# Moving V's transposes ahead of a round's projections, and reordering the first bodies of a pipelined transformer block

## What was changed

V's projection vT runs a round earlier (two rounds before its use, as q and k do), and its transposes (vback) run first in a round, right behind the contexts, instead of between the two pairs' transposed probabilities. There are two lists left; the last job of the second stands between the second pair's transposed probabilities and the next scores, and all others of it stand before. Rounds 0 and 1 of body 0 and round 0 of body 1 are "early": ScalarE takes a weight piece ahead of the contexts' high parts, and the first exp ahead of the dense evacuations. VectorE's splits of weight pieces and the sums move accordingly, in round 2 of body 0 TensorE does an output product ahead of the front's transposes (xf), and in body 1 the transposes xb go from round 0 to round 1. The work itself is the same. The core of the diff:

```diff
-    v, vback = two("vT", m + 1), two("vback", m + 1)
+    v, vback = two("vT", m + 2), two("vback", m + 1)
+    xb = both("xb", k, 0, 1)
     if r == 0:
-        parts = (qk0 + both("aback", k, 0, 1) + qk1 + v + both("down", k - 1, 0), vback + both("down", k - 1, 1),
-                 both("xb", k, 0, 1) + both("yback", k - 1, 0, 1))
+        parts = (vback + both("aback", k, 0, 1) + qk0 + qk1 + v + both("down", k - 1, 0, 1),
+                 (xb if k else []) + both("yback", k - 1, 0, 1))
+    elif r == 1 and k == 0:
+        parts = (vback + qk0 + xb + qk1 + both("logit", k, 0) + up[0] + up[1] + v, up[2])
     elif r == 1:
-        parts = (qk0 + both("logit", k, 0) + up[0] + qk1 + up[1] + v, vback + up[2][:1], up[2][1:])
+        parts = (vback + qk0 + both("logit", k, 0) + up[0] + qk1 + up[1] + v, up[2])
+    elif r == 2 and k < 0:
+        parts = (vback + both("woa", a, 0) + xf + both("woa", a, 1), qk0 + qk1 + v)
     elif r == 2 and b < LAST:
-        parts = (v + wT + up[3] + xf + both("woa", a, 0), qk0 + vback, qk1 + both("woa", a, 1))
+        parts = (vback + wT + up[3] + xf + both("woa", a, 0), qk0 + qk1 + v + (both("woa", a, 1) if tok else []))
     elif r == 2:
-        parts = (v + wT + up[3] + both("woa", a, 0, 1), vback, [])
+        parts = (vback + wT + up[3] + both("woa", a, 0), both("woa", a, 1))
     elif b < 0:
-        parts = (qk0 + v + qk1 + tok, vback, [])
+        parts = (two("vT", m + 1) + qk0 + vback + qk1 + v + tok, [])
     else:
-        parts = (qk0 + tok + v + qk1, vback + both("wob", a, 0), both("wob", a, 1))
+        parts = (vback + qk0 + tok + qk1 + v + ([] if tok or b == LAST else both("woa", a, 1)), both("wob", a, 0, 1))
+    if b < 0 and r == 2:
+        parts = (qk0 + qk1, [])
...
-EXP_BEHIND = {False: (("k", 1), ("k", 1), ("vT", 1), ("vT", 0)), True: (("k", 1), ("v", 0), ("u", 1), ("vT", 0))}
+EXP_BEHIND = {False: (("k", 1), ("k", 1), ("woa", 0), ("k", 1)), True: (("k", 1), ("v", 0), ("u", 1), ("k", 1))}
...
                     if ahead:
                         probs_transposed(ahead[0])
-                    for j in between:
+                    for j in between[:-1]:
                         dense(*j)
                     if ahead:
                         probs_transposed(ahead[1])
-                    for j in behind:
+                    for j in between[-1:]:
                         dense(*j)
...
+                    early = b == 0 and r < 2 or (b, r) == (1, 0)
+                    if early:
+                        piece(split[0])
                     for p in pairs_of(m):
                         context_high_part(p)
...
-                    if ahead and r == 2:
+                    if early:
                         exp(ahead[0])
...
                     if back and r == 3:
                         low_part(b - 1, 0)
-                        low_part(b - 1, 1)
                     if ahead:
                         normal_probs(ahead[1])
+                    if back and r == 3:
+                        low_part(b - 1, 1)
```

More of the change, by code:

```diff
@@ L704, in _ @@
                     m = ROUNDS * b + r
-                    first, between, behind = round_jobs(b, r)
+                    first, between = round_jobs(b, r)
                     ahead = pairs_of(m + 1)
@@ L871, in _ @@
                         piece(split[0])
-                    if ahead and r == 2:
+                    if early:
                         exp(ahead[0])
-                    if front and r == 2:
-                        rows_front(b + 1, b + 2)
                     for kind, g, i in first:
                         dense(kind, g, i)
-                        if ahead and r != 2 and (kind, i % 2) == ("k", 0):
+                        place = kind, i % 2
+                        if ahead and not early and place == (("vback", 1) if r == 2 else ("k", 0)):
                             exp(ahead[0])
-                        if back and r == 3 and (kind, i % 2) == ("k", 0):
-                            high_part(b - 1, 0)
-                            high_part(b - 1, 1)
[L883 to L887, removed]
+                            if front and r == 2:
+                                rows_front(b + 1, b + 2)
+                        if b < 0 and place == ("vback", 1):
+                            piece(split[0])
+                        if ahead and place == (("k", 0) if early else EXP_BEHIND[back][r]):
+                            exp(ahead[1])
+                            if split and (early or b < 0):
+                                piece(split[1])
+                            elif split:
+                                piece(split[0])
+                            if back and r == 3:
+                                high_part(b - 1, 0)
+                        if back and r == 3 and place == ("vT", 1):
+                            high_part(b - 1, 1)
+                    if b >= 2 and r == 0:
                         rows_back(b - 1, (0, 1)).then_inc(ln_out["back"], 1)
@@ L898, in _ @@
                         probs_moved(ahead[0])
-                    for j in between:
+                    for j in between[:-1]:
                         dense(*j)
-                    if b >= 0:
+                    if b >= 0 and not early:
                         for i in split[1:]:
@@ L905, in _ @@
                         probs_moved(ahead[1])
-                    for j in behind:
+                    for j in between[-1:]:
                         dense(*j)
-                    if b < 0:
+                    if b < 0 and r == 2:
                         piece(split[1])
+                    if b == 1 and r == 0:
+                        rows_back(b - 1, (0, 1)).then_inc(ln_out["back"], 1)
                     if r == 0 and FIRST_SPLIT <= b + 3 < XTILES:
@@ L1250, in _ @@
                         scores_biased(ahead[0])
+                    if b < 0 and r == 3:
+                        piece(split[0] - 1)
                     for p in now:
@@ L1257, in _ @@
                         scores_biased(ahead[1])
-                    if r == 0:
+                    if r == 0 and b < 2:
+                        keys_summed(ahead[0])
                         if back:
@@ L1261, in _ @@
                             dense("aback", b - 1, 1)
-                        keys_summed(ahead[0])
+                        else:
+                            piece(split[0])
+                        keys_summed(ahead[1])
                         if back:
                             back_stats(b - 1)
-                        keys_summed(ahead[1])
-                        for i in split[:1]:
-                            piece(i)
+                            piece(split[0])
+                        piece(split[1])
                         if back:
@@ L1270, in _ @@
                             rows_back(b - 1, 2).then_inc(ln_out["back"], 1)
+                    elif r == 0:
+                        dense("aback", b - 1, 0)
+                        dense("aback", b - 1, 1)
+                        keys_summed(ahead[0])
+                        back_stats(b - 1)
+                        keys_summed(ahead[1])
+                        shift_of("back", b - 1)
+                        rows_back(b - 1, 2).then_inc(ln_out["back"], 1)
+                        dense("xb", b - 1, 0)
+                        dense("xb", b - 1, 1)
+                        dense("yback", b - 2, 0)
+                        dense("yback", b - 2, 1)
+                    if r == 1:
+                        if b == 1:
                             dense("xb", b - 1, 0)
                             dense("xb", b - 1, 1)
[L1273 to L1278, removed]
+                            keys_summed(ahead[0])
                         if back:
@@ L1281, in _ @@
                             dense("u", b - 1, 0)
-                        keys_summed(ahead[0])
+                        if b != 1:
+                            keys_summed(ahead[0])
+                        if b == 0:
+                            piece(split[0])
                         if back:
@@ L1285, in _ @@
                         keys_summed(ahead[1])
-                        for i in split[:1]:
-                            piece(i)
+                        if b > 0:
+                            for i in split[:1]:
+                                piece(i)
                         if back:
@@ L1314, in _ @@
                             lo_part(x_parts[1][:], xt[0][:], x_parts[0][:]).then_inc(x_split, 1)
-                        for i in split[1:]:
-                            piece(i)
+                        if b >= 0:
+                            for i in split[1:]:
+                                piece(i)
                     if r == 3:
@@ L1320, in _ @@
                         mixes = 0 <= b - 1 < LAST
+                        if b < 0:
+                            piece(split[0])
+                        if tile and b >= 0:
+                            dense("tok", b + 3, 0)
                         if mixes:
```

(5 more changed lines are left out.)

## The program it belongs to

```python
h = tok_ref(x, W, b, cls_token, pos_embedding, gamma, beta)   # patches @ W + b, class token, positions, layer norm
h = concatenate([h, txt], axis=1)                             # (32, 69, 256)
n = layernorm(h)
q, k, v = n @ Wq, n @ Wk, n @ Wv                              # 16 heads of 64
probs = softmax(einsum('bqhd,bkhd->bhqk', q, k) / 8 + position_bias)
h = h + einsum('bhqk,bkhd->bqhd', probs, v).reshape(32, 69, 1024) @ Wo
n = layernorm(h)
w, topi = top 2 of n @ gate_w, softmax over the two
s = silu(einsum('bnd,edr->bner', n, Wu)) * einsum('bnd,edr->bner', n, Wv)
h = h + sum over the two of w * (s @ Wo_expert)
```

## The kernel as it stood

| | |
|---|---|
| time, median of 3 runs | 523.3 us |
| profiled execution | 526.89 us, its span 525.2 us |
| mean granted TensorE clock | 0.973 |
| TensorE (PE) busy | 497.3 us, 95% |
| VectorE busy | 367.5 us, 70% |
| ScalarE busy | 292.4 us, 56% |
| GpSimd busy | 230.3 us, 44% |
| chain that ended last | PE 52%, VectorE 17%, issue 10%, GpSimd 10%, ScalarE 8% |

### One profiled run, no edit

One profiled execution on the slowest core, in us unless ns is written; L12 is line 12 of the kernel. 1 busy time (PEld: TensorE's weight loads), 2 busy tenths in 40 slices (PEclk: granted clock), 3 DMA queues, 4 the chain that ended last, 5 costly groups with the idle time before them and its releaser, 6 DMA issues.

```text
span 525.2 us, 13792 instructions
## 1 busy us (share of the span) xinstructions
PE 497.3 (95%) x5488; PEld 475.3 (90%) x5488; DVE 367.5 (70%) x813; ACT 292.4 (56%) x704; POOL 230.3 (44%) x240
## 2 busy tenths in 40 slices
PE   7897979989999999999999999999999999899995
PEld 6787869979989999999999999999999999899985
DVE  3756465857579695878678695878687794578573
ACT  3365555545655765466655665566655565566632
POOL 3334343333546254634555354534555353434422
PEclk9998799968999999999999999999999999899999
DMA  7533111300201102101201102101200101001100
GB/s 242 159 116 114 41 41 31 99 27 2 55 1 52 36 21 55 44 12 53 55 1 51 44 15 54 51 10 49 55 1 11 56 11 37 1 7 40 46 22 23
DMA packets 17005, 24.16 MB, mean 46 GB/s; under 512 B 1715, under 2 KB 13326, under 8 KB 16910
## 3 DMA queue, kind: packets, MB, share of 16 engines
q1 hardware_dynamic: 16696, 22.82, 15.4%
q10 hardware_dynamic: 246, 0.46, 0.2%
HBM read 19.74 MB, written 4.58 MB: 46 GB/s over the span
## 4 chain that ended last, share of the span: by engine, by line
PE 52%; DVE 17%; issue 10%; POOL 10%; ACT 8%; DMA 1%; DVEq 0%; ACTq 0%; POOLq 0%
PE psD L466 12%; PE psD L468 10%; PE psD L467 10%; PE psP L588 4%; PE psD L606 4%; PE psP L595 4%; PE psD L516 3%; DVE act_f L980 3%; POOL prob L1387 3%; POOL act_f L1372 3%; POOL prob L1381 3%; DVE prob L1173 2%; DVE mx L1178 2%; DVE sm L1187 1%; DVE ctxT_lo L925 1%
## 5 line engine op out<-in xcount | busy, mean ns | idle before, releaser
L1381 POOL TENSOR_TENSOR prob<-prob,mx 69x552 f32<-69x552 f32 x64 | 70.9, 1108 | 174.8 <-DVE mx L1178 174.8
L466 PE MATMUL psD<-XT_hi,Wqkv_hi 128*128 128x276 f32 x384 | 119.3, 311 | 4.2 <-DVE tokx L946 1.5
L468 PE MATMUL psD<-XT_hi,Wqkv_lo 128*128 128x276 f32 x384 | 113.1, 295 | 0.0
L467 PE MATMUL psD<-XT_lo,Wqkv_hi 128*128 128x276 f32 x384 | 112.3, 293 | 0.0
L1387 POOL TENSOR_TENSOR prob<-prob,rc 69x552 f32<-69x552 f32 x64 | 77.8, 1216 | 45.5 <-DVE rc L1189 45.4
L466 PEld LDWEIGHTS psD<-XT_hi,Wqkv_hi 128*128 128x128 f32 x384 | 74.1, 193 | 8.3 <-DVE tokx L946 2.6
L467 PEld LDWEIGHTS psD<-XT_lo,Wqkv_hi 128*128 128x128 f32 x384 | 74.1, 193 | 0.1
L468 PEld LDWEIGHTS psD<-XT_hi,Wqkv_lo 128*128 128x128 f32 x384 | 73.7, 192 | 0.0
L1173 DVE TENSOR_TENSOR prob<-psP,bias 69x552 f32<-69x552 f32 x64 | 46.2, 722 | 30.3 <-PE psP L588 30.1
L1187 DVE TENSOR_REDUCE sm<-prob 69x8 f32<-69x552 f32 x64 | 46.0, 718 | 21.5 <-ACT prob L786 21.5
L791 ACT CAST ctxT_hi<-psD 128x276 fp32r<-128x276 f32 x64 | 24.9, 390 | 57.1 <-PE psD L606 54.4
(11 more groups left out here) (221 smaller groups left out, 1181.4 us busy)
## 6 DMA issues: line engine op xcount, KB each, us to landing
gate_rows<-spread SPq DMA_DIRECT2D x14, 276.0 KB, 4.1
xt<-xp SPq DMA_DIRECT2D x9, 384.0 KB, 3.9
out<-gate_rows SPq DMA_DIRECT2D x7, 276.0 KB
stage<-wqkv SPq DMA_DIRECT2D x5, 384.0 KB, 4.3
h_res<-h SPq DMA_DIRECT2D x4, 276.0 KB
xt<-h SPq DMA_DIRECT2D x4, 276.0 KB
pos_rows<-posx SPq DMA_DIRECT2D x8, 128.0 KB, 3.9
text<-txt SPq DMA_DIRECT2D x8, 128.0 KB, 4.1
```

Source lines behind the costliest of these rows:

```text
L466: pe.matmul(out_ap, w[0], x[0], start=first, stop=False)
L467: pe.matmul(out_ap, w[0], x[1], start=False, stop=False)
L468: return pe.matmul(out_ap, w[1], x[0], start=False, stop=last)
L1381: pool.tensor_tensor(pr[:], pr[:], mx[m % 2][:].unsqueeze(2).to_broadcast((S, 2 * GB, S)), ALU.subtract).then_inc(shifted, 1)
```

## Measured

The edit cost 1.9% of the run time.

The changed kernel takes 532.76 us (median of four, 530.98 to 535.33) against 522.78 us before, a ratio of 1.0192 with a 95% interval of 1.0138 to 1.0245: slower by 10 us, where 513 us and a range of 504 to 521 us had been forecast. The profiled execution takes 533.47 us, its span 531.7 us, at a mean granted clock of 0.984. The execution that was profiled before the change (526.89 us, clock 0.973) is longer than most later runs of that kernel, which took 520 to 524 us at a clock of 0.978 to 0.986, so the two traces lie 6.5 us apart, not 10, and show more clock given back than the medians do.

The account below looks back on a forecast made before the run. The prediction took TensorE to bound the kernel. Gains of 5 (idle time) + 3 (clock) + 2 (steady bodies) = 10 us gave 523.3 - 10 = 513.3 us; it predicted 513.0 us, range 504.0 to 521.0.

Parts of the forecast that it names:

- First bodies: In the first bodies, TensorE's idle time and lowered clock were to give back 5 us and 3 us.
- the idle time: TensorE's idle time in the first bodies, 9.6 us, put down to the softmax chain; about half, 5 us, was to go.
- the three stretches that the forecast had named: Stretches of the first bodies where TensorE stood idle for 3.7, 4.0 and 1.9 us, at clocks of 0.96, 0.85 and 0.74.
- The clock's part: In the first bodies, a quarter to a half of the 11.9 us lost to low clock returns, 3 us likeliest.
- Steady bodies: In the steady bodies, waits of 5.1 us for emptied vT go, less new waits for probabilities and banks: 2 us net.
- The strongest way to the other side: New waits for probabilities and banks, about 1 us in each of eight bodies, longer low clock: about 527 us; slower had 0.10.

## Looking back

### Why the prediction was wrong

It forecast 513 us, 10 us faster; the kernel became 10 us slower. **The main cause: in a steady body the new order costs TensorE about 2.3 us, so that the body's period rises from 58.6 to 60.9 us.** About 1.5 us of it come from two V projections that left a stretch paced by VectorE, and 0.8 us from ScalarE's order. With V's projections put back into that stretch and ScalarE's rows moved ahead of an evacuation, the period was 58.50 us and the time 517.99 us, 0.9915 of the kernel before (0.9884 to 0.9946). That run projects part of V from the previous group's rows, so it is a measurement of time and not a kernel to keep.

**First bodies (8 us forecast: 5 of idle time, 3 of clock): right in direction; the idle time was over-sized.** The lists fill body 0 better. Up to the gates' transpose wT of body 1 the two profiled executions differ by 6.8 us: 2.7 us less idle time of TensorE, and 4.1 us less busy time with about as many matmuls, at a granted clock of 0.95 instead of 0.91. The idle time fell by half of what was forecast. In the three stretches that the forecast had named it fell from 9.6 to 4.4 us, but body 1 got a new gap: TensorE waits 2.87 us there for probabilities, in a stretch from 79 to 105 us that had no idle time before. The clock's part is likely larger in these two traces than in the medians, since the profiled execution before had a clock of 0.973 and most others 0.978 to 0.986. With both steady losses taken back the kernel is 4.1 us faster than before (517.99 against 522.06 us), which is what everything else in the change is worth, in the first bodies and in the last ones.

**Steady bodies (2 us gain forecast): this step failed; measured, 11.4 us were lost between the gates' transpose of body 1 and that of body 7.** TensorE's idle time between the two rose from 7.0 to 16.9 us. The prediction counted 5.1 us of TensorE's waits for the emptied vT (V's projection) as gain once they went. They went. But it had put them ahead of V's transposes, and 3.7 of the 5.1 us stood elsewhere: in round 2, ahead of an up product that takes over vT's bank. That lies in the stretch from the logits in round 1 to the output product behind the front's transposes in round 2, and there TensorE does not set the pace: the stretch took 16.47 us before and 16.47 us after, with the same 36 VectorE instructions, busy 14.90 us. A wait of TensorE there was slack of VectorE's pace, not a cost. And moving V's projection a round earlier put it, in round 2, into the next group, so that it had to go behind that group's transposes, outside the stretch: 12 matmuls, some 1.5 us, that had been hidden now cost their full time. Put back into the stretch (with the previous group's rows), they brought the period to 59.35 us; with the two output products there in their place, where every input exists, it was 59.34 us and the time 523.83 us.

**The xb transposes (of the normalised rows, in round 0): not seen.** The prediction looked at what the new lists do to TensorE and did not follow ScalarE through the same lists. ScalarE empties the jobs of the first list and then writes the normalised rows; with the second down product now in that list, the rows wait for it: their last input was there at 288.95 us, and they started at 289.82 us. TensorE waited 1.06 us for them. The Trainium skill says in "PSUM — Partial Sum Buffer" (section "Engine vs sequencer instructions") that the queues of ScalarE, VectorE and GpSimd are strictly first in, first out; the trace agrees: ScalarE stood idle for 1.11 us, up to 289.53 us, although the work behind the awaited one could have started at 288.95 us. With the rows moved ahead of that evacuation, and TensorE's order untouched, the wait fell to 0.23 us and the period by 0.84 us.

**The strongest way to the other side (new waits for probabilities and banks, 1 us a body, and a low clock that lasts longer, 527 us) named the right side and less than half the price.** The waits for the contexts' banks did appear, 0.67 us a body ahead of the gates' transpose, but as a symptom: with more work behind them in the stretch they stayed at 0.67 us and cost nothing. The waits for probabilities came to 1.6 us in all from 131 to 500 us, besides the one of 2.87 us in body 1. The clock was not lower: 0.984 in the mean, against 0.973.

Left open: how the 4 us of the medians divide between the first bodies and the last ones, and between less idle time and more clock. Of the 1.9 us that the trace after is longer behind the last body's gates' transpose, some 1.5 us do not come from the order: of the five runs that start from the changed kernel, all with its order there, four took 38.4 us in their traces and one 39.9 us like the changed kernel itself, with the same 272 recorded matmuls busy for 30.8 or 32.3 us.

### What to carry to other kernels

A wait of the busiest engine is worth its time only if that engine paces the stretch that it stands in: measure the stretch between two fixed events, and see which engine's work has the same length whatever the first one does. Moving a job a round ahead also moves it across the point where its input is made, and so from a stretch where it was hidden to one where it is paid. When one list drives two engines, follow the list through both: a job added ahead of an activation can delay it on the second engine even if the first is better off, as the normalised rows were here by the second down product.

### What was not expected of the hardware

TensorE at 95% busy hid a stretch that VectorE paced. From the logits in round 1 to the output product in round 2 TensorE read 15.89 us busy of 16.47 us, VectorE 14.90 us; by busy shares TensorE was the limit, yet taking some 1.5 us of matmuls from it shortened the stretch by nothing, and putting other work of that size back made it 16.54 us, 0.07 us longer.
